# A four-stage graph network on eight cores: loads limited to three in flight, identity products ahead of the first transposes, the gate's kept share made apart, the last group's norm on VectorE, and a new order of all pieces

## What was changed

A load now waits until at most two earlier ones are still under way. The order of the loads is new. TensorE gets pieces `warm`, which multiply the identity with itself into a bank that is free (24 products in all: 12 and 4 ahead of the first transposes, 4 on each side of `scores:0`). The sigmoid of z is made as 1 - z, `kept` makes -(z * x) on VectorE, and `blend` is a product and a subtraction where it was three instructions. For group 3 alone the statistics are read from PSUM, VectorE subtracts the mean and multiplies with gamma while GpSimd makes the root, and VectorE multiplies with the root and adds beta; the copy, ScalarE's normalisation and GpSimd's two instructions fall away for this group. The lists of all five engines are new. (The dictionary `load` is renamed `landed`.)

```diff
+IN_FLIGHT = 3
+
+WARM = [12, 4, 4, 4]
+
+FAST = [3]
...
-        "load_x:0 load_w:2 load_cols:0 load_w:3 load_adj:0 load_w:0 load_w:1 load_x:1 load_rows:0 load_w:4 load_adj:1 "
+        "load_x:0 load_cols:0 load_w:0 load_w:2 load_w:3 load_w:1 load_x:1 load_adj:0 load_rows:0 load_w:4 load_adj:1 "
...
-        "nx_turned:0 fuse:0 fuse:1 q:0 k:0 v:0 nx_turned:1 scores:0 q:1 k:1 v:1 scores:1 probs_turned0:0 "
+        "warm:0 warm:1 nx_turned:0 fuse:0 q:0 k:0 v:0 fuse:1 warm:3 scores:0 warm:2 nx_turned:1 q:1 k:1 scores:1 "
...
+        "root1:0 x_plus_bo:0 root1:1 x_plus_bo:1 split_hi:4 root1:2 probs0:0 probs1:0 split_hi:5 split_hi:6 "
...
+        "split_hi:0 nxT:0 split_hi:1 split_hi:2 q:0 edges:0 k:0 split_hi:3 nxT:1 exps0:0 q:1 edges:1 k:1 exps1:0 "
...
+        "stats1:0 apply1:0 split_lo:0 nx_split:0 split_lo:1 split_lo:2 masks:0 stats1:1 v:0 stats1:2 apply1:1 "
...
+        "mean2:2 mean3:2 Y_lo2:3 oT_lo:2 Y_lo3:3 mean0:3 stats_3:0 mean1:3 mean2:3 mean3:3 stats_3:1 gated_nh:2 "
+        "oT_lo:3 kept:2 n_before_tanh:2 blend:2 stats_3:2 gated_nh:3 n_before_tanh:3 kept:3 blend:3 stats_3:3 result:3 ",
...
+            issued = []
+
+            def load(dst, src, sem):
+                before = [sem_before for i, sem_before in enumerate(issued[:len(issued) - IN_FLIGHT + 1]) if sem_before not in issued[i + 1:]]
+                if before:
+                    sp.wait_ge(before[-1], 16 * issued.count(before[-1]))
+                issued.append(sem)
+                sp.dma_start(dst, src).then_inc(sem, 16)
...
-                sp.wait_ge(lab["result_done"], g.now)
+                if g.group in FAST:
+                    sp.wait_ge(lab["last_done"], FAST.index(g.group) + 1)
+                else:
+                    sp.wait_ge(lab["result_done"], g.now)
...
-                reciprocal_root(lab["mv3"], norms["_3"], lab["rstd3"], g, True, g.now)
+                reciprocal_root(lab["mv3"], norms["_3"], lab["rstd3"], g, g.group not in FAST, g.now)
...
-                    pool.tensor_scalar(t[:, :, :], t[:, :, :], 0.5, 0.5, ALU.mult, ALU.add).then_inc(done, 1)
+                    pool.tensor_scalar(t[:, :, :], t[:, :, :], half, 0.5, ALU.mult, ALU.add).then_inc(done, 1)
...
-                r_sigmoid=sigmoid_of(rn_of, lab["r_tanh"], lab["r_done"]), z_sigmoid=sigmoid_of(z_of, lab["z_tanh"], lab["z_done"]),
+                r_sigmoid=sigmoid_of(rn_of, lab["r_tanh"], lab["r_done"]), z_sigmoid=sigmoid_of(z_of, lab["z_tanh"], lab["z_done"], -0.5),
...
+            kept_step = {}
+
+            def norm_stats(norm, mv_done, g, source=None):
                 mv, stats = norm[MV][:, g.group], stats_of[g.group]
                 for b in range(PAIR):
-                    last = dve.bn_stats(stats[:, b, :], X[:, g.group, b, :])
+                    last = dve.bn_stats(stats[:, b, :], X[:, g.group, b, :] if source is None else source[:, b, :])
...
+            def kept(g):
+
+                h, rest = hT_full_of[g.group % 2][:, :, :], z_of[g.group % 2][:, :, :]
+                dve.wait_ge(lab["z_done"], g.now)
+                dve.scalar_tensor_tensor(out=h, in0=rest, scalar=1.0, in1=h, op0=ALU.subtract, op1=ALU.mult).then_inc(dve_step, 1)
+                kept_step[g.group] = own.next()
+
             def blend(g):
-                h, n, z, new = (t[g.group % 2][:, :, :] for t in (hT_full_of, rn_of, z_of, new_of))
+                h, n, rest, new = (t[g.group % 2][:, :, :] for t in (hT_full_of, rn_of, z_of, new_of))
                 dve.wait_ge(lab["n_done"], g.now)
-                dve.tensor_tensor(new, h, n, ALU.subtract).then_inc(dve_step, 1)
+                dve.tensor_tensor(new, rest, n, ALU.mult).then_inc(dve_step, 1)
                 dve.wait_ge(dve_step, own.next())
-                dve.wait_ge(lab["z_done"], g.now)
-                dve.tensor_tensor(new, new, z, ALU.mult).then_inc(dve_step, 1)
-                dve.wait_ge(dve_step, own.next())
-                dve.tensor_tensor(new, new, n, ALU.add).then_inc(lab["newT_done"], 1)
+                dve.tensor_tensor(new, new, h, ALU.subtract).then_inc(lab["newT_done"], 1)
 
             def stats_3(g):
-                dve.wait_ge(lab["new_rows"], g.now)
-                norm_stats(norms["_3"], lab["mv3"], g)
+                if g.group not in FAST:
+                    dve.wait_ge(lab["new_rows"], g.now)
+                    norm_stats(norms["_3"], lab["mv3"], g)
+                    return
+                dve.wait_ge(lab["new_psum"], g.now)
+                rows_in = halves(bank_pair(g)[1][:, :])
+                norm_stats(norms["_3"], lab["mv3"], g, rows_in)
+                dve.wait_ge(lab["mv3"], g.now)
+                mv = norms["_3"][MV][:, g.group]
+                for b in range(PAIR):
+                    last = dve.scalar_tensor_tensor(out=X[:, g.group, b, :], in0=rows_in[:, b, :], scalar=mv[:, b, 0:1],
+                                                    in1=rows[:, ROW["norm_g3"], :], op0=ALU.subtract, op1=ALU.mult)
+                last.then_inc(dve_step, 1)
+                kept_step["result", g.group] = own.next()
+
+            def result(g):
+                dve.wait_ge(lab["rstd3"], g.now)
+                dve.wait_ge(dve_step, kept_step["result", g.group])
+                rstd = norms["_3"][RSTD][:, g.group]
+                for b in range(PAIR):
+                    last = dve.scalar_tensor_tensor(out=X[:, g.group, b, :], in0=X[:, g.group, b, :], scalar=rstd[:, b:b + 1],
+                                                    in1=rows[:, ROW["norm_b3"], :], op0=ALU.mult, op1=ALU.add)
+                last.then_inc(lab["last_done"], 1)
...
+            def warm(i):
+
+                for _ in range(WARM[i.group]):
+                    pe.matmul(bank[5][:, 0:P], ident[:, :], ident[:, :], start=True, stop=True, skip_group_check=True)
```

More of the change, by code:

```diff
@@ L60 @@
     "sp":
-        "load_x:0 load_w:2 load_cols:0 load_w:3 load_adj:0 load_w:0 load_w:1 load_x:1 load_rows:0 load_w:4 load_adj:1 "
-        "load_w:5 load_rows:1 load_w:6 load_w:8 load_w:7 load_w:10 load_w:9 load_w:11 load_adjT:0 load_w:14 load_w:12 "
+        "load_x:0 load_cols:0 load_w:0 load_w:2 load_w:3 load_w:1 load_x:1 load_adj:0 load_rows:0 load_w:4 load_adj:1 "
+        "load_w:5 load_rows:1 load_w:6 load_w:7 load_w:8 load_w:9 load_adjT:0 load_w:10 load_w:11 load_w:14 load_w:12 "
         "load_w:13 store:0 store:1 store:2 store:3 ",
     "pool":
[8 rows of a table removed]
-    "act":
[14 rows of a table removed]
-    "dve":
[40 rows of a table removed]
[8 rows of a table added]
+    "act":
[13 rows of a table added]
+    "dve":
[40 rows of a table added]
 }
@@ L338, in __getitem__ @@
                 return self.ev[event]
-        load = sems("first_x_landed x_landed first_adj_landed adj_landed cols_landed first_rows_landed fused_psum w_hi w_hi_pool w_lo w_lo_pool setup_done")
+        landed = sems("first_x_landed x_landed first_adj_landed adj_landed cols_landed first_rows_landed fused_psum w_hi w_hi_pool w_lo w_lo_pool setup_done")
         w_landed = {first: nc.alloc_semaphore(name=f"w{first}_landed") for first in sorted(set(LANDING.values()))}
@@ L347, in build @@
             "maskT_done count_psum mean_w_done hT_psum hT_full hT_lo Y_psum Y_hi Y_lo sums mean oT_psum oT_hi oT_lo r_psum r_tanh r_done "
-            "z_psum z_tanh z_done nh_psum hn_done ni_psum pre_done n_done newT_done new_psum new_rows mv3 rstd3 z3 result_done stored")
+            "z_psum z_tanh z_done nh_psum hn_done ni_psum pre_done n_done newT_done new_psum new_rows mv3 rstd3 z3 result_done last_done stored")
         dve_step, pool_step = nc.alloc_semaphore(name="dve_step"), nc.alloc_semaphore(name="pool_step")
@@ L378, in wait_hi @@
             if chunk in HI_POOL:
-                eng.wait_ge(load["w_hi_pool"], HI_POOL.index(chunk) + 1)
+                eng.wait_ge(landed["w_hi_pool"], HI_POOL.index(chunk) + 1)
             else:
-                eng.wait_ge(load["w_hi"], HI_ACT.index(chunk) + 1)
+                eng.wait_ge(landed["w_hi"], HI_ACT.index(chunk) + 1)
         def hid_of(g, p):
@@ L391, in _ @@
         def _(sp):
+            issued = []
[5 more added lines that the diff above has]
+                sp.dma_start(dst, src).then_inc(sem, 16)
             def load_x(g):
                 if g.group == 0:
-                    sp.dma_start(X[:, 0, :, :], x_g[0]).then_inc(load["first_x_landed"], 16)
+                    load(X[:, 0, :, :], x_g[0], landed["first_x_landed"])
@@ L395, in load_x @@
                 else:
-                    sp.dma_start(X[:, 1:, :, :], x_g[1:].rearrange("g p b d -> p g b d")).then_inc(load["x_landed"], 16)
+                    load(X[:, 1:, :, :], x_g[1:].rearrange("g p b d -> p g b d"), landed["x_landed"])
             def load_adj(g):
                 if g.group == 0:
-                    sp.dma_start(adj_in[:, 0, :, :], adj_g[0]).then_inc(load["first_adj_landed"], 16)
+                    load(adj_in[:, 0, :, :], adj_g[0], landed["first_adj_landed"])
                 else:
```

(89 more changed lines are left out.)

## What the kernel has to compute

```python
# x: (64, 128, 256) f32, adj: (64, 128, 128) int
# L0: encoder block, 8 heads, with the adjacency as additive edge bias and as mask
nx = ln(x); q, k, v = nx @ wq + bq, nx @ wk + bk, nx @ wv + bv
x1 = x + softmax(q k^T / sqrt(32) + where(adj > 0, 0.1 * adj * adj, -inf)) v @ wo + bo
x  = x1 + gelu(ln(x1) @ w1 + b1) @ w2 + b2
# L1: twice: masked attention with 128 features, x = ln(x + attn(x) x @ Wc.T)
# L2: masked attention with 256 features, x = ln(x + softmax(Q K^T / 16) V @ Wo + bo)
# L3: for d in 1..4: mean over neighbours with adj == d; then a gated unit and a norm
out = relu(concat_d(mean_d(x)) @ Wd.T + bd)
r = sigmoid(out @ Wri.T + bri + x @ Wrh.T + brh)
z = sigmoid(out @ Wzi.T + bzi + x @ Wzh.T + bzh)
n = tanh(out @ Wni.T + bni + r * (x @ Wnh.T + bnh))
new = (1 - z) * n + z * x
y = (new - mean(new)) / sqrt(var(new) + 1e-5) * gamma + beta
```

## The kernel as it stood

| | |
|---|---|
| time, median of 3 | 275.28 us (275.27 to 275.35) |
| the profiled execution | 275.9 us, span of its slowest core 273.7 us |
| mean granted clock of TensorE, by core | 0.951 to 0.963 of full speed |
| TensorE busy | 239.2 us, 87% of the span; 138.06 us of the 140 us from 60 to 200 us |
| TensorE busy from 0 to 40 us | 24.3 us |
| VectorE, ScalarE, GpSimd busy | 74%, 58%, 51% |
| pieces of the start (trace) | first transposes 7.01 us, `fuse` 9.97 us, `q:0` 16.30 us, `scores:0` 22.08 us, first `exps0` 26.42 us, first `probs_turned` 33.40 us |
| pieces of the end (trace) | last matmul ends 263.97 us, last product or sum on GpSimd ends 271.14 us |
| durations at the end (trace) | VectorE: two statistics 0.75 us, their aggregate 0.25 us, two three-operand instructions of 128x256 0.88 us; GpSimd: variance 0.22 us, power 0.71 us |

### Profiler output for the unedited kernel

How to read it: one execution, slowest core, us unless ns; L and a number is a source line. 1 busy time by engine, 2 the same in 40 slices (tenths; PEclk the granted TensorE clock), 3 DMA queues, 4 the chain that set the end, 5 groups by cost and what they waited for, 6 DMA issues and landing times.

```text
span 273.7 us, 5290 instructions; the slowest of 8 cores (270.3 to 273.7 us)
## 1 busy us (share of the span) xinstructions
PE 239.2 (87%) x1944; PEld 223.5 (82%) x1944; DVE 201.7 (74%) x572; ACT 159.2 (58%) x413; POOL 138.5 (51%) x172
## 2 busy tenths in 40 slices
PE   0798478989999999999999999999899999999810
PEld 0597357879989998998999999898899997899710
DVE  2379977888998867697898688989957477885340
ACT  0565857649949888648976756753432535435331
POOL 2010826460671631349846877796557530027674
PEclk9999955999999999999999999999999999999965
DMA  6999300000400000410000500000000000001111
GB/s 134 285 260 317 142 0 2 0 4 0 151 7 2 2 0 2 125 29 2 0 4 16 216 0 1 2 0 0 2 0 2 0 1 2 0 0 42 38 34 42
DMA packets 6857, 12.81 MB, mean 47 GB/s; under 512 B 560, under 2 KB 4656, under 8 KB 6704
## 3 DMA queue, kind: packets, MB, share of 16 engines
q1 hardware_dynamic: 6832, 12.48, 15.1%
HBM read 11.43 MB, written 1.05 MB: 46 GB/s over the span
## 4 chain that ended last, share of the span: by engine, by line
PE 54%; ACT 11%; DVE 11%; POOL 9%; issue 7%; DMA 5%; SPq 1%; POOLq 0%; ACTq 0%; DVEq 0%
PE bank L1055 13%; PE bank L1057 12%; PE bank L1056 12%; PE bank L1049 8%; DMA X<-in_x 5%; ACT prob L616 4%; PE bank L1044 4%; PE bank L1137 2%; DVE stats L759 2%; POOL rstd L466 2%; ACT X L685 2%; DVE X L949 1%; ACT L616 1%; POOL X L499 1%; PE bank L1343 1%
## 5 line engine op out<-in xcount | busy, mean ns | idle before, releaser
L490 POOL TENSOR_TENSOR prob<-prob,share_e 128x1024 f32<-128x1024 f32 x8 | 15.5, 1936 | 34.8 <-DVE share_e L874 34.8
L685 ACT ACTIVATE X<-X,offset,rstd 128x256 f32<-128x256 f32 x32 | 17.5, 597 | 17.3 <-POOL offset L470 17.3
L616 ACT ACTIVATE prob<-prob,shift_e 128x128 f32<-128x128 f32 x64 | 24.8, 390 | 0.0
L759 DVE BATCH_NORM_STATS2 stats<-X 128x6 f32<-128x256 f32 x48 | 18.0, 418 | 9.1 <-ACT X L738 4.4
L1055 PE MATMUL bank<-xT_hi,w_lo 128*128 128x256 f32 x80 | 24.2, 302 | 0.4 <-DVE xT_lo L775 0.4
L1056 PE MATMUL bank<-xT_lo,w_hi 128*128 128x256 f32 x80 | 22.7, 283 | 0.0
L1057 PE MATMUL bank<-xT_hi,w_hi 128*128 128x256 f32 x80 | 22.6, 283 | 0.0
L1055 PE MATMUL bank<-n2T_hi,w_lo 128*128 128x256 f32 x64 | 19.2, 300 | 1.4 <-ACT hid_lo_full L638 0.9
L638 ACT ACTIVATE hid_lo_full<-bank,cols 128x256 f32<-128x256 f32 x32 | 13.5, 473 | 10.7 <-PE bank L1057 10.7
L1055 PE MATMUL bank<-w_hi,hid_lo 128*128 128x256 f32 x64 | 19.0, 296 | 0.0
L1055 PE MATMUL bank<-w_hi,xT_lo 128*128 128x256 f32 x64 | 18.7, 292 | 0.0
(11 more groups left out here) (163 smaller groups left out, 931.5 us busy)
## 6 DMA issues: line engine op xcount, KB each, us to landing
w_lo_full<-in_w SPq DMA_DIRECT2D x13, 512.0 KB, 9.8
w_hi_full<-in_w SPq DMA_DIRECT2D x2, 512.0 KB, 7.0
rows<-in_rows SPq DMA_DIRECT2D x1, 1024.0 KB, 13.1
out_rows<-X SPq DMA_DIRECT2D x4, 256.0 KB, 2.2
X<-in_x SPq DMA_DIRECT2D x1, 768.0 KB, 13.4
adj_in<-in_adjT SPq DMA_DIRECT2D x1, 512.0 KB, 5.2
rows<-in_rows SPq DMA_DIRECT2D x1, 384.0 KB, 15.6
adj_in<-in_adj SPq DMA_DIRECT2D x1, 384.0 KB, 16.8
```

The lines of the kernel that those rows point to most:

```text
L490: pool.tensor_tensor(p_, p_, share.unsqueeze(2).broadcast_to([P, HEADS, P]), ALU.mult).then_inc(ev["prob"], 1)
L616: last = act.activation(p_, p_, ACT.Exp, bias=shift[:, h:h + 1], scale=att_scale, accum_out=total[:, h:h + 1])
L685: last = act.activation(X[:, g.group, b, :], X[:, g.group, b, :], ACT.Identity, bias=offset[:, b:b + 1], scale=rstd[:, b:b + 1])
L759: last = dve.bn_stats(stats[:, b, :], X[:, g.group, b, :])
```

## Expected

TensorE is busy for 138 of 140 us from 60 to 200 us, so time was to be had only at the two ends: 275.28 - 4.6 (end) - 3.7 (start) = 267.0 us, range 263.5 to 271.0.

## Measured

Faster: a run takes 2.6% less time than it did.

The changed kernel takes 0.9743 of the time of the kernel before, 95% interval 0.9718 to 0.9769: 268.2 to 268.6 us, 7 us less than 275.3. (Its median over all six runs, 274.63 us, contains three in which two cores of one die ran at a granted clock of about 0.87; the ratio leaves them out.) The profiled execution took 268.2 us, its slowest core 266.2 us.

What follows compares the result with a forecast made beforehand.

Steps and rivals of the forecast that it cites:

- The end: After the last matmul, a chain of waits: 7.17 us becomes 3.2 us; with the shorter blend, 4.6 us less.
- The start: Up to the first turned probabilities: X of groups 1 to 3 and these probabilities some 4 us sooner; 3.7 us taken.
- Nothing for the new order in the middle: Between the two ends, where TensorE is busy for 138 of 140 us, the new order was taken to gain nothing.
- One `fuse` behind q, k and v: At the start, one fuse (3.3 us) moves behind q, k and v of group 0, so these start earlier.
- The identity products don't prevent the low clock after 35 us: At the start, clock 0.50 from 35 to 40 us; identity products, spent 10 us earlier, don't prevent it by themselves.
- The strongest way to the slower side: Late weights at the start, 10 us more low clock and gaps in the middle give 277 us; slower: chance 0.04.

## Looking back

### Why the prediction was right, and which of its steps was not

The main cause of the 2.6% (7 us) is the end of the kernel. Half of the gain is there without anything else: with the new end alone, in the old order of pieces, the kernel took 0.9876 of the time before (271.96 us), and with the last group's norm put back into the changed kernel 0.9882 (272.5 us). The other half is the new order of the pieces: with new order and new end, but no identity products and no limit on the loads, the ratio is 0.9743, that of the full change.

- **The end, forecast as 4.6 us less: right.** It was taken as a chain of waits with nothing beside it. The norm takes 3.31 us where it took 7.17, and from the last gate product to the end of the span it is 10.2 us after 14.9, so 4.65 us (by the medians of the eight cores 10.2 after 14.7, 4.5 us). Of these 4.1 come with the end alone; the last 0.6 need the new order, since in the old one GpSimd still adds a row to group 2 when the last root is wanted, and starts it 0.87 us after its input is there.
- **The start, forecast as 3.7 us less: the step that failed.** It was argued that X of groups 1 to 3 would land 4 us sooner with three loads in flight, that GpSimd would no longer be held up by a late weight chunk, and that the first probabilities would so be turned 4 us sooner. X landed 2.1 us sooner on the slowest core and 1.2 us by the medians. GpSimd is still held up, and for longer: its split of the fifth weight chunk, which stands ahead of the first product that makes probabilities, starts at 27.6 us where it started at 25.7 (medians of eight cores), and waits for the load in every core (no run moved this split, so its share of the miss isn't measured). The first turned probabilities came at 32.6 us after 32.4 by the medians, and the first scores at 21.5 after 21.4. What the start gave in place of 3.7 us is some 1.6 us: 1.2 us by the spans for the new list of loads and the new head of the other lists, and 0.4 us for the limit and the identity products together (median span of all cores 265.6 us without them, 265.2 with), which the ratio doesn't tell from nothing.
- **"Nothing for the new order in the middle": wrong, and in the other direction.** With the old order for the first 60 us and the new one from there on the median span was 266.8 us, with the old order throughout 268.45, with the new throughout 265.6 (all three with the new end, without identity products and without the limit). The later part is worth some 1.65 us (0.6 of it the free GpSimd at the very end), so about 1 us lies in the middle. What was missed at the start came in part from here. That the time, 268.6 us, lies only 1.6 us above the forecast of 267.0 and inside the range is owed to this and to the end; for the start it is luck.
- **One `fuse` behind q, k and v: right that it helps and that q, k and v start earlier** (12.76 after 16.30 us), but the first scores hardly do. With the second `fuse` back in front the median span was 1.4 us longer (the ratio 0.9778 after 0.9743, with intervals that overlap). The two `fuse` take 6.42 us in a row, but 3.78 and 1.89 us with q, k and v between them: the second then takes half the time for the same products, as it runs at the full clock; that is 0.75 us of it.
- **The identity products don't prevent the low clock after 35 us: right, but they shorten it.** The granted clock is 0.66 from 25 to 30 us and 0.68 from 35 to 40 us with them. From 20 to 50 us its mean over the eight cores is 0.894, and 0.831 without them. Eight of the 24 products stand around the first scores, from 19.0 to 23.3 us, so not all are spent early. They also make the first transposes 0.60 in place of 1.09 us and the first `fuse` 1.99 in place of 3.78 us on the slowest core (2.7 us by the median). Little of all this reaches the end: the ratio is 0.9775 without them, and 0.9743 both with them and the limit and without either. The Trainium skill, "TensorE: Matmul & The Clock Gate", section "What's actually happening", says that the throttled state is the default and that activity releases it; the 1.09 and 0.60 us for the same four transposes agree.
- **The strongest way to the slower side** was that the limit brings weights late while the order gets new gaps. The weight chunk did come 1.9 us later to GpSimd, but about as late without the limit (27.3 us), and it didn't eat the gain. With the old lists of the engines the danger was real: the new end, the limit, the identity products and the new list of loads with those lists took 1.02 of the time before. There ScalarE waits 7.15 us for the adjacency ahead of weight splits whose data has long landed.

What stays open is how the order turns into time. TensorE's idle time between 60 us and the last gate product is, by the medians of the eight cores, 2.1 us in the kernel before, 2.5 us with the new end alone, 2.8 us with the old head and the new order behind it, and 1.3 us with the new order throughout. So the new head shows as 1.5 us less idle time after 60 us, though its first scores and its first turned probabilities weren't sooner (21.5 and 33.6 us after 21.4 and 32.0, by the medians); the new order behind the old head shows as no less idle time, but as 0.7 us less work left for TensorE at 60 us. No run takes these apart further.

### What to carry to other kernels

A chain at the very end in which each engine waits for the one before was the one place here where a sum of durations came out: it gave 4.6 us and 4.65 were there. At the start, where several engines wait for several loads, an earlier landing is worth only what the last of the waits allows; find what else each engine's list has ahead of the first long stage (here rows of biases, and on GpSimd a weight chunk that is needed much later) before a sooner load is put into the sum. Read such moments on all cores: the slowest core had its first scores 1.0 us sooner, the median core not at all. And a list of loads goes with the lists of its readers: whatever an engine has ahead of its first needed piece must have landed too. With the new loads and the old lists of the readers the kernel took 1.02 of the time before.

### What the runs showed of the hardware that was not expected

- The view by windows gives a granted clock of 1.00 from 9.9 to 16.3 us in the kernel before, while the 16 matmuls of `fuse` there have a median duration of 634 ns; in the changed kernel it is 379 ns for the same form. Without the identity products the first eight of them take 3.78 us and the later eight 1.89 us, twice as quick, and the column stands at 1.00 for both. So in the first microseconds of a run the duration of a known form tells the clock better than the column does:

```profile
L1049 PE MATMUL bank<-w_hi_full x16: 379/634/794, 10.0 to 16.3; 128*128 128x256 f32 x16
```

```profile
L1094 PE MATMUL bank<-w_hi_full x16: 377/379/483, 11.1 to 18.8; 128*128 128x256 f32 x16
```

  The lines are of the kernel before and of the changed one (shortest, median and longest duration in ns, first and last start). The Trainium skill, "TensorE: Matmul & The Clock Gate", section "Seeing it yourself", warns that recorded throttle events can be unreliable; here the column and the durations contradict each other.
- Whether the full clock that a burst of identity products brings outlasts a wait isn't certain: with the same 16 products ahead, and idle waits of 3.14 and 3.17 us behind them, the first `fuse` took 1.99 us in the changed kernel and 3.78 us in the one without the limit on loads (the slowest core of each). It differs between the cores of one execution too: in the changed kernel from 1.99 to 3.38 us, and 3.78 us on all eight without the products.
